# Graph transformer on eight cores: one graph's adjacency mask moved from VectorE to GpSimd, with a new order of the steps

## The edit

- The two halves of the second graph's mask are made by GpSimd, with the same `tensor_scalar`; they signal a semaphore of their own, and each reader waits on the semaphore of its graph. The first graph's halves stay on VectorE.
- `TABLE` and `DELAY` are new, so the order on every engine changes.
- `MOVERS` is new: copies by VectorE go from 1 to 2 and from 3 to 4 in layer 0 (first and second graph), from 11 to 14 and from 4 to 8 in layer 1, and from 11 to 7 and from 11 to 12 in layer 3; ScalarE's change by as many the other way.
- In `LEAKS` the first tile's leaky ReLU of the first graph goes from ScalarE to VectorE. In `EDGES` layer 2 has six heads on ScalarE as before, now four and two.

```diff
-w0:0 ht:0.0 stats:0 ht:0.1 stats:1 v0:0.0 norm:0 mask:0.0 s2:0 norm:1 v0:0.1 e:0.0 mask:0.1 e:0.1 ht:1.0 ht:1.1
-lk:0.0 mask:1.0 v0:0.2 s2:1 tr:0.0 v0:0.3 e:0.2 e:0.3 v0:1.0 tr:0.1 e:1.0 pv0:0.0 v0:1.1 lk:1.0 pv0:0.1 e:1.1
-elu:0.0 tr:0.2 v0:1.2 tr:0.3 mask:1.1 elu2:0.0 pv0:0.2 pv0:0.3 e:1.2 v0:1.3 elu:0.1 tr:1.0 elu2:0.1 stats:2 tr:1.1
-pv0:1.0 tr:1.2 pv0:1.1 pv0:1.2 ht:2.0 e:1.3 ht:2.1 qk:2.0.0 norm:2 qk:2.0.1 elu:1.0 tr:1.3 ad:0 pv0:1.3 elu2:1.0
...
+w0:0 stats:0 ht:0.0 ht:0.1 norm:0 mask:0.0 s2:0 v0:0.0 v0:0.1 mask:1.0 v0:0.2 stats:1 norm:1 e:0.0 ht:1.0 v0:0.3
+mask:1.1 ht:1.1 e:0.1 mask:0.1 tr:0.0 s2:1 tr:0.1 pv0:0.0 e:0.2 v0:1.0 e:0.3 v0:1.1 lk:1.0 e:1.0 pv0:0.1 v0:1.2
+e:1.1 tr:0.2 tr:0.3 e:1.2 pv0:0.2 elu:0.0 pv0:0.3 v0:1.3 elu2:0.0 tr:1.0 elu:0.1 bias:0 tr:1.1 elu2:0.1 stats:2
+pv0:1.0 tr:1.2 pv0:1.1 pv0:1.2 norm:2 ht:2.0 e:1.3 ht:2.1 ad:0 elu:1.0 qk:2.0.0 qk:2.0.1 tr:1.3 pv0:1.3 elu2:1.0
...
 MOVERS = {
-    0: "aada",
-    1: "dadd",
-    2: "aaaadaaadaaaaddddaadadadaaadaaad",
-    3: "aaaaaadaaadaaaaaadaaaaaaaaaaaada",
-    6: "aaddaaaadddaaadaaaaaaaaaadddadda",
-    7: "daaaaadaaadddaddaaaddaaaaaddaaaa",
+    0: "dada",
+    1: "dddd",
+    2: "addaaadaddaaadaadaaddaadadaddaad",
+    3: "daaaadddaaddaaaaadaaaaaaaaaaaaad",
+    6: "aaaaadadaadadaaaaaaaaaaaaaadadad",
+    7: "daaadadaaaaddaadaddadaadaaadaaad",
 }
 
-EDGES = {4: "ddaaddad", 5: "adadddda"}
-
-LEAKS = {0: "addd", 1: "addd"}
+EDGES = {4: "ddaaddaa", 5: "ddadddad"}
+
+LEAKS = {0: "dddd", 1: "addd"}
...
-    "mask": {"mask_ready": "dve"}, "maskt": {"maskt_made": "pe", "maskt_ready": "dve"},
+    "mask": {"mask_by_dve": "dve"}, "maskt": {"maskt_made": "pe", "maskt_ready": "dve"},
...
 
 
 def events_of(step):
+    if step[0] == "mask" and step[1] == 1:
+        return {"mask_by_pool": "pool"}
     more = {}
     if step == LAST:
         return {"gate_made": "pe", "tile_tanh": "act", "tile_ready": "dve"}
...
 def score_taken(step):
 
     return "scores_moved" if step[0] == "sc" else "ramp_ready" if ramps(step) else "edges_ready"
+
+
+def masked(g):
+
+    return "mask_by_pool" if g == 1 else "mask_by_dve"
 
 
 def unpack(n):
...
                     eng.wait_ge(S["out_made"], done("out_made", QUARTERS[quarter - 2]))
                 else:
 
-                    eng.wait_ge(S["mask_ready"], done("mask_ready", ("mask", quarter, 1)))
+                    eng.wait_ge(S[masked(quarter)], done(masked(quarter), ("mask", quarter, 1)))
             dst = probs_t[quarter % 2][:, head, :, (t % 2) * P:(t % 2 + 1) * P]
             return copy(dst, bank[:, :].rearrange("p (c q) -> p c q", c=NT))
 
...
                         .then_inc(S["rstd_ready"], 1)
                     if v == 0:
                         constants()
+                if kind == "mask" and v == 1:
+                    j = step[2]
+                    pool.wait_ge(adj_loaded[g][j], 16)
+                    half = slice(2 * N * j, 2 * N * (j + 1))
+                    gp.tensor_scalar(mask[g][:, :, :].rearrange("p t n -> p (t n)")[:, half], adj[g][:, half], 0.0,
+                                      MASKED, op0=ALU.is_equal, op1=ALU.mult).then_inc(S["mask_by_pool"], 1)
                 if kind == "bias":
 
                     raw, cut, keep = rb[0:3, 0:D], rb[0:3, D:2 * D], diff[0:3, 0, 0:2]
...
                     dve.wait_ge(S["wa_made"], done("wa_made", step))
                     vec.tensor_copy(wa[:, :, :], bank[:, 0:208].rearrange("p (c a) -> p c a", c=DC))\
                         .then_inc(S["wa_ready"], 1)
-                if kind == "mask":
+                if kind == "mask" and v == 0:
                     j = step[2]
                     dve.wait_ge(adj_loaded[g][j], 16)
                     half = slice(2 * N * j, 2 * N * (j + 1))
                     vec.tensor_scalar(mask[g][:, :, :].rearrange("p t n -> p (t n)")[:, half], adj[g][:, half], 0.0,
-                                      MASKED, op0=ALU.is_equal, op1=ALU.mult).then_inc(S["mask_ready"], 1)
+                                      MASKED, op0=ALU.is_equal, op1=ALU.mult).then_inc(S["mask_by_dve"], 1)
                 if kind == "maskt":
                     j = step[2]
                     dve.wait_ge(S["maskt_made"], done("maskt_made", step))
...
                     buf = probs[turn(step, SCORES) % RING]
                     sm = small[g]
                     dve.wait_ge(S["s2_ready"], done("s2_ready", ("s2", v)))
-                    dve.wait_ge(S["mask_ready"], done("mask_ready", ("mask", v, t // 2)))
+                    dve.wait_ge(S[masked(v)], done(masked(v), ("mask", v, t // 2)))
                     probs_free(dve, step)
                     dve.sem_inc(carried, 1)
                     vec.tensor_tensor_reduce(out=buf[:, :], in0=s2b[g], in1=mask[g][:, t, :], scale=1.0,
...
                 if kind == "maskt":
                     j = step[2]
                     pe.wait_ge(setup_pool, 4)
-                    pe.wait_ge(S["mask_ready"], done("mask_ready", ("mask", g, 1)))
+                    pe.wait_ge(S[masked(g)], done(masked(g), ("mask", g, 1)))
                     dst = pmisc_b[turn(step, MISC) % 2]
                     for k in range(2):
                         for t in range(NT):
```

More of the change, by code:

```diff
@@ L65 @@
 TABLE = """
-w0:0 ht:0.0 stats:0 ht:0.1 stats:1 v0:0.0 norm:0 mask:0.0 s2:0 norm:1 v0:0.1 e:0.0 mask:0.1 e:0.1 ht:1.0 ht:1.1
-lk:0.0 mask:1.0 v0:0.2 s2:1 tr:0.0 v0:0.3 e:0.2 e:0.3 v0:1.0 tr:0.1 e:1.0 pv0:0.0 v0:1.1 lk:1.0 pv0:0.1 e:1.1
-elu:0.0 tr:0.2 v0:1.2 tr:0.3 mask:1.1 elu2:0.0 pv0:0.2 pv0:0.3 e:1.2 v0:1.3 elu:0.1 tr:1.0 elu2:0.1 stats:2 tr:1.1
-pv0:1.0 tr:1.2 pv0:1.1 pv0:1.2 ht:2.0 e:1.3 ht:2.1 qk:2.0.0 norm:2 qk:2.0.1 elu:1.0 tr:1.3 ad:0 pv0:1.3 elu2:1.0
-vp:2.0 elu:1.1 sc:2.0 sc:2.1 wa:0 elu2:1.1 vp:2.1 sc:2.2 tr:2.0 sc:2.3 tr:2.1 sc:2.4 sc:2.5 stats:3 qk:2.1.0 sc:2.6
@@ new lines @@
+e:1.1 tr:0.2 tr:0.3 e:1.2 pv0:0.2 elu:0.0 pv0:0.3 v0:1.3 elu2:0.0 tr:1.0 elu:0.1 bias:0 tr:1.1 elu2:0.1 stats:2
+pv0:1.0 tr:1.2 pv0:1.1 pv0:1.2 norm:2 ht:2.0 e:1.3 ht:2.1 ad:0 elu:1.0 qk:2.0.0 qk:2.0.1 tr:1.3 pv0:1.3 elu2:1.0
+vp:2.0 elu:1.1 sc:2.0 sc:2.1 elu2:1.1 vp:2.1 stats:3 sc:2.2 sc:2.3 tr:2.0 qk:2.1.0 sc:2.4 sc:2.5 tr:2.1 sc:2.6
+qk:2.1.1 tr:2.2 tr:2.3 sc:2.7 sc:2.8 tr:2.4 sc:2.9 tr:2.5 sc:2.10 tr:2.6 sc:2.11 tr:2.7 sc:2.12 wa:0 sc:2.13 tr:2.8
+sc:2.14 pv:2.0 tr:2.9 norm:3 sc:2.15 tr:2.10 tr:2.11 sc:2.16 maskt:0.0 tr:2.12 tr:2.13 sc:2.17 ht:3.0 sc:2.18
@@ new lines @@
+tr:2.14 ht:3.1 ri:2.0 sc:2.19 tr:2.15 sc:2.20 tr:2.16 qk:3.0.0 tr:2.17 sc:2.21 sc:2.22 sc:2.23 tr:2.18 tr:2.19
+sc:2.24 qk:3.0.1 tr:2.20 tr:2.21 rb:2.0 sc:2.25 sc:2.26 tr:2.22 sc:2.27 pv:2.1 tr:2.23 sc:2.28 no:2.0 tr:2.24
+tr:2.25 sc:2.29 sc:3.0 tr:2.26 tr:2.27 sc:2.30 lk:0.0 sc:2.31 tr:2.28 pv:2.2 sc:3.1 tr:2.29 lk:0.1 tr:2.30 ri:2.1
+tr:2.31 pv:2.3 sc:3.2 sc:3.3 rb:2.1 sc:3.4 no:2.1 tr:3.0 tr:3.1 sc:3.5 sc:3.6 y:2.0 y:2.1 tr:3.2 tr:3.3 sc:3.7
+stats:4 qk:3.1.0 norm:4 sc:3.8 qk:3.1.1 tr:3.4 tr:3.5 sc:3.9 sc:3.10 ht:4.0 tr:3.6 ht:4.1 sc:3.11 rows:4 vp:4.0
@@ new lines @@
+tr:3.7 sc:3.12 cols:4 sc:3.13 vp:4.1 sc:3.14 sc:3.15 tr:3.8 tr:3.9 xp:4 vp:3.0 xa:4.0 xa:4.1 tr:3.10 xa:4.2 tr:3.11
+xb:4.0 xb:4.1 xa:4.3 xb:4.2 vp:3.1 xb:4.3 sc:3.16 tr:3.12 pv:3.0 tr:3.13 sc:3.17 sc:3.18 maskt:0.1 bc:4.0 bc:4.1
+tr:3.14 tr:3.15 ms:4.0 ms:4.1 bc:4.2 lk:1.1 ms:4.2 ms:4.3 pc:4.0 sc:3.19 sc:3.20 bc:4.3 sc:3.21 pc:4.1 tr:3.16
+bc:4.4 pc:4.2 ri:3.0 bc:4.5 pc:4.3 tr:3.17 bc:4.6 sc:3.22 pc:4.4 bc:4.7 pc:4.5 sc:3.23 pc:4.6 tr:3.18 sc:3.24
+maskt:1.0 tr:3.19 sc:3.25 sc:3.26 pc:4.7 maskt:1.1 tr:3.20 sc:3.27 sc:3.28 tr:3.21 sc:3.29 tr:3.22 z2:4 tr:3.23
@@ new lines @@
+elu:4.0 elu:4.1 pv:3.1 rb:3.0 elu2:4.0 tr:3.24 tr:3.25 no:3.0 elu2:4.1 tr:3.26 sc:3.30 stats:6 tr:3.27 norm:6
+sc:3.31 pv:3.2 tr:3.28 tr:3.29 ri:3.1 ht:6.0 tr:3.30 ht:6.1 tr:3.31 pv:3.3 qk:6.0.0 qk:6.0.1 rb:3.1 no:3.1 y:3.0
+sc:6.0 sc:6.1 sc:6.2 y:3.1 tr:6.0 sc:6.3 vp:6.0 stats:5 tr:6.1 sc:6.4 norm:5 tr:6.2 sc:6.5 sc:6.6 sc:6.7 tr:6.3
+ht:5.0 ht:5.1 tr:6.4 sc:6.8 sc:6.9 rows:5 vp:5.0 tr:6.5 cols:5 sc:6.10 sc:6.11 vp:5.1 xp:5 tr:6.6 sc:6.12 vp:6.1
+xa:5.0 xa:5.1 xa:5.2 xb:5.0 tr:6.7 xa:5.3 xb:5.1 xb:5.2 sc:6.13 xb:5.3 pv:6.0 sc:6.14 qk:6.1.0 bc:5.0 tr:6.8 tr:6.9
@@ new lines @@
+qk:6.1.1 tr:6.10 bc:5.1 ms:5.0 ms:5.1 ms:5.2 ms:5.3 bc:5.2 sc:6.15 pc:5.0 sc:6.16 bc:5.3 sc:6.17 bc:5.4 pc:5.1
+pc:5.2 bc:5.5 tr:6.11 pc:5.3 sc:6.18 tr:6.12 bc:5.6 pc:5.4 sc:6.19 tr:6.13 bc:5.7 pc:5.5 pc:5.6 sc:6.20 tr:6.14
+lk:0.2 tr:6.15 sc:6.21 lk:1.2 sc:6.22 ri:6.0 pc:5.7 tr:6.16 sc:6.23 sc:6.24 tr:6.17 sc:6.25 tr:6.18 z2:5 sc:6.26
+tr:6.19 tr:6.20 pv:6.1 elu:5.0 elu:5.1 elu2:5.0 elu2:5.1 tr:6.21 tr:6.22 tr:6.23 stats:7 tr:6.24 sc:6.27 rb:6.0
+tr:6.25 norm:7 sc:6.28 no:6.0 tr:6.26 sc:6.29 sc:6.30 tr:6.27 ht:7.0 ht:7.1 tr:6.28 sc:6.31 qk:7.0.0 qk:7.0.1
@@ new lines @@
+tr:6.29 tr:6.30 vp:7.0 vp:7.1 ri:6.1 rb:6.1 pv:6.2 sc:7.0 tr:6.31 sc:7.1 cn:6.0 sc:7.2 sc:7.3 tr:7.0 sc:7.4 tr:7.1
+sc:7.5 qk:7.1.0 tr:7.2 tr:7.3 sc:7.6 sc:7.7 sc:7.8 tr:7.4 qk:7.1.1 tr:7.5 sc:7.9 sc:7.10 tr:7.6 sc:7.11 pv:6.3
```

(5 more changed lines are left out.)

## What the kernel has to compute

```python
h = jnp.maximum(_layernorm(x, axis=-1), 0.0)
x = x + _L0_gnn_ref(h, adj, L0_gnn_w, L0_gnn_a1, L0_gnn_a2)        # one head, additive scores
...
x = x + _L1_gnn_ref(h, adj, L1_gnn_Wq, L1_gnn_Wk, L1_gnn_Wv, L1_gnn_Wo)   # 8 heads, dot product
...
x = x + _L2_gnn_ref(h, adj, L2_gnn_W, L2_gnn_a)                    # 8 heads, additive scores
...
x = x + _L3_gnn_ref(h, adj, L3_gnn_Wq, L3_gnn_Wk, L3_gnn_Wv, L3_gnn_Wg, L3_gnn_bg)  # 8 heads, gate
```

```python
hidden = jnp.einsum('bni,io->bno', features, w)
s1 = hidden @ a1
s2 = hidden @ a2
e = jax.nn.leaky_relu(s1 + jnp.swapaxes(s2, 1, 2), negative_slope=ALPHA)
e = jnp.where(graph == 0, NEG_INF, e)
attn = jax.nn.softmax(e, axis=-1)
h_prime = jnp.einsum('bij,bjo->bio', attn, hidden)
return jax.nn.elu(h_prime)
```

## The kernel as it stood

| | |
|---|---|
| time, median of 3 | 313.97 us (313.88 to 316.15) |
| the profiled execution | 313.81 us, span 312.1 us on its slowest core |
| TensorE busy | 294.4 us, 94% of the span |
| VectorE busy | 249.2 us, 80% |
| ScalarE busy | 224.2 us, 72% |
| GpSimd busy | 60.3 us, 19% |
| busy in 12 to 24 us: TensorE, VectorE, ScalarE, GpSimd | 11.97, 10.71, 7.51, 1.29 us |
| busy in 24 to 36 us: the same | 10.79, 10.36, 8.96, 0.00 us |
| busy in 36 to 48 us: the same | 10.19, 8.72, 4.94, 1.01 us |
| chain that ended last | TensorE 75%, VectorE 7%, ScalarE 5%, issue 5%, GpSimd 5% |

### Its profile

The page is one execution under the profiler, slowest core; times in us unless marked ns, Lnnn a source line. Parts: engine busy times, 40 slices in busy tenths (PEclk is TensorE's granted clock), DMA queues, the critical chain, the costliest instruction groups (busy, mean ns, idle before and its releaser), DMA issues.

```text
span 312.1 us, 7564 instructions; the slowest of 8 cores (311.0 to 312.1 us)
## 1 busy us (share of the span) xinstructions
PE 294.4 (94%) x2700; PEld 227.9 (73%) x2700; DVE 249.2 (80%) x640; ACT 224.2 (72%) x533; POOL 60.3 (19%) x112
## 2 busy tenths in 40 slices
PE   7999998999999999999979889999987999999994
PEld 7777757667777687889755758589865667778763
DVE  2699767999986966989994697799899678895834
ACT  1287453999997789966975289984798669777740
POOL 1300100240000124347610014606741000000000
PEclk9999999999999999999999999999999999999999
DMA  6990006263350272000000800072000262701101
GB/s 156 316 295 10 0 1 153 52 134 70 84 122 2 59 154 59 2 2 7 2 0 7 194 3 1 2 159 48 4 2 1 56 148 47 158 0 35 36 2 67
DMA packets 14938, 20.68 MB, mean 66 GB/s; under 512 B 2355, under 2 KB 7734, under 8 KB 14902
## 3 DMA queue, kind: packets, MB, share of 16 engines
q1 hardware_dynamic: 14902, 20.20, 26.6%
HBM read 6.56 MB, written 1.05 MB: 24 GB/s over the span
## 4 chain that ended last, share of the span: by engine, by line
PE 75%; DVE 7%; ACT 5%; issue 5%; POOL 5%; SPq 2%; DMA 1%; DVEq 0%; POOLq 0%; ACTq 0%
PE ptrans L1147 14%; PE pmisc L1110 8%; PE pscore L1140 7%; PE pout L1175 6%; PE pmisc L1155 5%; PE ptrans L1254 4%; PE pmisc L1102 4%; PE pmisc L1235 4%; PE pout L1019 3%; PE pmisc L1071 3%; PE pscore L1226 2%; PE pmisc L1226 2%; PE pmisc L1084 2%; PE pmisc L1189 2%; PE pscore L1243 2%
## 5 line engine op out<-in xcount | busy, mean ns | idle before, releaser
L715 ACT ACTIVATE probs<-probs,shift 128x512 f32<-128x512 f32 x128 | 91.5, 720 | 13.4 <-DVE shift L858 13.4
L858 DVE CUSTOM_DVE_ANT_0 probs<-pscore,mask 128x512 f32<-128x512 f32 x128 | 83.6, 685 | 11.9 <-issue 6.7
L1147 PE MATMUL ptrans<-ident,probs 128*128 128x128 f32 x544 | 77.8, 274 | 6.2 <-ACT probs_t L724 4.2
L1147 PEld LDWEIGHTS ptrans<-ident,probs 128*128 128x128 f32 x544 | 63.3, 141 | 24.1 <-issue 10.7
L724 ACT ACTIVATE probs_t<-ptrans 128x512 f32<-128x512 f32 x91 | 52.1, 592 | 9.2 <-PE ptrans L1147 8.4
L1140 PE MATMUL pscore<-stack 96*128 96x512 f32 x128 | 52.5, 463 | 1.0 <-DVE shift L858 0.7
L434 DVE COPY probs_t<-ptrans 128x512 f32<-128x512 f32 x37 | 25.0, 686 | 9.1 <-PE ptrans L1147 9.1
L549 POOL TENSOR_TENSOR rstd<-vare,power 128x4 f32<-128x4 f32 x8 | 8.4, 1048 | 123.8 <-DVE vare L807 123.8
L1175 PE MATMUL pout<-probs_t,val 128*32 128x256 f32 x480 | 29.0, 382 | 0.2 <-DVE ot L886 0.2
L938 DVE SCALAR_TENSOR_TENSOR edges<-pscore,steep_sj,edge_t 128x512 bf16<-128x512 f32 x40 | 26.9, 742 | 0.9 <-PE pscore L1243 0.8
L1254 PEld LDWEIGHTS ptrans<-part,edges 128*128 128x128 bf16 x768 | 24.7, 97 | 1.7 <-issue 1.6
(11 more groups left out here) (147 smaller groups left out, 472.8 us busy)
## 6 DMA issues: line engine op xcount, KB each, us to landing
stack<-split SPq DMA_DIRECT2D x96, 128.0 KB, 2.4
probs_t<-in_adj SPq DMA_DIRECT2D x4, 512.0 KB, 9.5
x<-in_x SPq DMA_DIRECT2D x4, 256.0 KB, 5.0
result<-hn SPq DMA_DIRECT2D x3, 256.0 KB, 2.2
w_v<-in_wv SPq DMA_DIRECT2D x2, 256.0 KB, 8.9
w_qk<-in_wg SPq DMA_DIRECT2D x1, 512.0 KB, 4.9
ot<-in_w0t SPq DMA_DIRECT2D x1, 256.0 KB, 3.8
w_s<-in_w SPq DMA_DIRECT2D x1, 256.0 KB, 5.6
```

The lines of the kernel that those rows point to most:

```text
L715: sc.activation(buf[:, :], buf[:, :], ACT.Exp, scale=-1.0, bias=shift[g][:, step[2]:step[2] + 1], accum_out=sums[g][:, b, t, head:head + 1 ...
L858: vec.tensor_tensor_reduce(out=probs[turn(step, SCORES) % RING][:, :], in0=pscore[turn(step, SCORE_BANKS) % 3][:, :], in1=mask[g][:, t, :] ...
L1147: last = nc.tensor.transpose(dst[:, P * c:P * c + P], src[:, P * c:P * c + P], ident[:, :])
```

## Forecast, written ahead of the run

The prediction took TensorE to bound the kernel, busy 294.4 of 312.1 us. From 313.97 us it took 2.7 us of shorter waits and added 1.2 us for fuller VectorE, about 312.5 us, range 308.5 to 317.5 us.

## Measured

The edit cost 2.8% of the run time.

The changed kernel takes 323.72 us (322.27 to 325.25) where the kernel before takes 314.27 us on the same chip: a ratio of 1.0283, with a 95% interval of 1.0247 to 1.0320. It is slower by 9.5 us between the medians, 8.9 us by the ratio. The profiled execution has a span of 322.0 us on its slowest core, core 5, against 312.1 us before.

A forecast was written before the change was run, and what follows sets the result against it.

The forecast's parts named there:

- GpSimd is idle then, its halves are needed only by the second graph, so no wait of TensorE on them.: Layer 0 masks: GpSimd makes two halves, estimated at 2 to 2.6 us per 1024 columns, with no TensorE wait expected.
- VectorE ends about 1.2 us fuller in layer 0.: Layer 0: VectorE sheds 1.4 us of masks, gains 1.2 us of leaky ReLU and 1.4 us of copies; 1.2 us set against gains.
- The largest wait, for ScalarE's copies, gives back perhaps 2 us, and an earlier first score tile about 0.7.: TensorE's 4.2 us wait for ScalarE's copies shrinks by 2 us; first score tile, no longer behind second mask half, gains 0.7.
- The way to the other side,: TensorE's in-order queue: three or four more waits behind late VectorE results make 319 us; slower by over 1% had chance 0.22.
- The prediction's 2 to 2.6 us: Layer 0 masks: estimated GpSimd time for one mask half of 1024 columns, set beside 528 columns in 1338 ns.

## Review

### Why the prediction was wrong

The prediction was 312.5 us, with 308.5 to 317.5 as its range; the kernel took 323.7. Its main cause is work on GpSimd in layer 0, where VectorE is the fullest feeder of TensorE: the two mask halves, and the bias chain that the new table and delays put right behind them. With both taken off GpSimd there, the kernel took 318.1 us; put alone into the kernel before, they made it 3.7 us slower. The rest is the new split of the work and the new order.

**"GpSimd is idle then, its halves are needed only by the second graph, so no wait of TensorE on them."** This step failed: the price of GpSimd's work to the other engines was put at nothing. No engine waits for the masks: the first reader, a score tile of the second graph, comes at 27.9 us and the masks are done at 24.5. But GpSimd's instructions lengthen VectorE's: a leaky-ReLU instruction took 1.34 us in place of 0.48, the first graph's mask half 1.18 in place of 0.69, and ten instructions together 3.8 us more. A copy by VectorE that TensorE needs came late with them, and TensorE waited 3.69 us ahead of 16 matmuls of layer 0's output where it had waited 0.62. With GpSimd's masks and early bias both taken away, in the same order, no VectorE instruction was lengthened and that wait was 1.53 us. The cost of an operation was taken for its duration on its own engine; what it does to a neighbour was not asked.

The Trainium skill, page "SBUF — State Buffer", section "Who interferes with whom", says that VectorE and GpSimd share a pair of SBUF ports, that a VectorE instruction in a 2-port mode contends with GpSimd, and that one with two SBUF inputs contends with a GpSimd instruction that reads SBUF. The trace agrees that the two engines collide, by the lengths above. The section also calls the shared pair an exclusive lock and says of the 2-port modes that whoever issues first has the pair for its whole instruction while the other is blocked. There the trace differs: GpSimd's two mask halves ran from 17.0 to 24.5 us, 3.6 to 3.7 us each, the most by which a VectorE instruction was longer beside them is 0.86 us, and one with both inputs in SBUF ran at 18.00 us in 0.68 us, its length of before.

**What was not seen: the bias chain.** The delay of `bias` on GpSimd goes from 12 to 2 and its place in the table to the front, which sends nine operations from 61 us, in layer 1, to 24.5 us. They touch three partitions, and they cost more than the masks: with the chain put back late the changed kernel took 320.4 us instead of 323.7, and in the old order the masks alone cost 0.8 us, with the early bias 3.7. No engine waited for the chain itself: GpSimd's next operation, at 44.5 us, came after 12.8 us of idle time in which GpSimd waited for VectorE. At 61 to 66 us of the kernel before, VectorE's instructions beside the same chain kept their 0.68 to 0.69 us: those take an input from PSUM there, where the lengthened ones of layer 0 read SBUF alone. That reason is argued, not tested.

**What was not priced: the clock.** On core 5 the 16 matmuls behind the wait took 6.33 us instead of 3.69, at a granted clock of 0.82 from 24 to 36 us, that is partly at the lower of its two levels, 1.2 instead of 2.4 GHz. The time is that of the slowest core, and here cores differ: in the same execution two cores waited 3.70 us, one kept the clock, the other lost it (core 3, then core 4):

```profile
32.56 3.69 PE L1168 MATMUL pmisc<-val,vx 128*128 128x256 f32 x16 [3.70 <-issue]
```

```profile
32.00 5.38 PE L1168 MATMUL pmisc<-val,vx 128*128 128x256 f32 x16 [3.70 <-issue]
```

On core 5 these matmuls alone show 2.6 of the 9.9 us by which the slowest span grew. Cores 2 and 3, whose clock stayed full, ended at 318.3 and 318.6 us, core 5 at 322.0, so the clock's whole share is some 3.5 us by this comparison. That is an estimate: cores differ by up to 1.1 us in the kernel before too, where no clock fell in these stages.

**"VectorE ends about 1.2 us fuller in layer 0."** The sign was right. Its size was not measured by itself: without the GpSimd work, and so with the masks back on VectorE, giving the two copies and the leaky ReLU back to ScalarE took 318.1 us to 316.7. That is 1.4 us for 2.5 us of VectorE work, or 2.2 us with each time held against the kernel before as it ran beside it, so 1.2 us of time for 1.2 us of work was near and rather high.

**"The largest wait, for ScalarE's copies, gives back perhaps 2 us, and an earlier first score tile about 0.7."** The first term gave nothing: 4.2 us in 7 waits before, 4.3 us in 7 after, though VectorE took four more of these copies. The waits are of a copy that TensorE is early for, and a new order made as many of them. The first score tile starts at 15.82 us in place of 16.03 on the slowest core, 0.2 us earlier. Behind layer 0 the new order, with its split of the later layers, even costs 1.9 us: with GpSimd's part and the split of layer 0 undone the kernel took 316.7 us against 314.8, and began layer 1 only 0.3 us later than before on the mean of the cores. A wait of about 3 us for the transfer that fills the stacks of q and k, 0.3 us before, stands there; that it is the cause was read from the trace and not tested. With the split of the later layers undone as well, the kernel took 330.6 us, so what the order costs by itself there stays open.

**The way to the other side,** that the order leaves TensorE behind late VectorE results more often, 319 us, named the kind of wait that came. It laid it to the order, where GpSimd made most of it (1.53 us without GpSimd's part, 3.69 with it), and stopped 5 us short.

The parts, each against the kernel before as it ran beside it: GpSimd's work alone 3.7 us, the new split in layer 0 2.2, the new order with its split of the later layers 1.9. That is 7.8 of 9.5 us. The remaining 1.7 us would arise where they meet, as GpSimd's part costs 5.6 us in the new order, where VectorE is fuller and the wait it lengthens is 1.53 us to begin with. But by the ratios only 1.2 us remain, and the interval of each run is about as wide to either side, so that this last part is not shown.

### What to carry to other kernels

Work moved to an idle GpSimd need not be free while VectorE is the engine that others wait for: look in the trace at VectorE's instructions of the same stretch, one by one, against their length elsewhere. Read a new order per engine and ask what else it brings into that stretch; here nine tiny operations that the change didn't name cost more than the two large ones that it did. And price a long wait of TensorE with the clock that it may lose on some of the cores, since the slowest core sets the time.

### What the runs showed of the hardware

- A GpSimd `tensor_scalar` on 128x1024 elements, integers in and bf16 out, took 3.63 to 5.07 us over all cores and runs beside a busy VectorE, which does it in 0.69: five to seven times as long. How long it takes beside an idle VectorE no run shows. The prediction's 2 to 2.6 us came from another operation's time per column.
- The lengthening goes both ways and needs no large operation: on three partitions of 256 elements GpSimd's cast took 0.64 instead of 0.39 us and its subtraction 1.13 instead of 0.72, and VectorE's reduction beside it 1.14 instead of 0.69.
- TensorE's clock was full on the way through layer 0 in the kernel before, with the masks alone and with the order without GpSimd's work, where the slowest core waited 0.62, 0.62 and 1.53 us ahead of the 16 matmuls. Where the waits were 2.1 to 3.7 us it fell on some cores and stayed on others at the same wait in the same execution: it fell on six cores of eight in the changed kernel, on three with the masks back on VectorE and the bias chain early, on four with GpSimd's part in the old order, on one with the masks on GpSimd and the late bias.
